# Graph network on one core: three pieces of work put elsewhere in the instruction order

### Which function is being tuned?

```python
x = layernorm(x + gat(x, src, dst))                       # 50000 nodes x 128, 12500 edges
x = layernorm(x + gin(x, edge_attr, src, dst))

def gat_layer(x, W, a, src, dst, n, concat):              # 8 heads of 64, then one of 128
    h = x @ W
    score = (h @ a[:f])[src] + (h @ a[f:])[dst]
    edge_e = exp(-leaky_relu(score, 0.2))
    rowsum = segment_sum(edge_e, src, n)
    msg = segment_sum(edge_e[:, None] * h[dst], src, n)
    h_prime = msg / (rowsum[:, None] + 1e-16)
    return elu(h_prime) if concat else h_prime

def gin(x, edge_attr, src, dst):
    x_src, x_dst = x[src], x[dst]
    sim = sum(x_src * x_dst) / (norm(x_src) * norm(x_dst))
    mask = ((sim + 1) * 0.5 >= 0.5)
    agg = segment_sum(relu(x_src + edge_attr) * mask[:, None], dst, n)
    return relu((x * (1 + eps) + agg) @ W1 + b1) @ W2 + b2
```

### What does the change do?

In layer 1 POOL issues the puts of turn t-1 before the gathers of turn t+3. In layer 2 the copy into xs_all becomes a function of its own, called for turn t-2 at the end of ScalarE's turn t. In the edge stage ScalarE squares the rows of turn t+1 within turn t, ahead of its copy of turn t's edge sums out of PSUM; VectorE's products move from the start of a turn to the end of the turn before.

```diff
--- before.py
+++ after.py
@@ -763,10 +763,10 @@
                 if not isinstance(turn, int) or turn >= 2:
                     pool.wait_ge(rows_out[w], half_use * (16 * U))
                     pool.sem_inc(g2_free, 1)
+                if not isinstance(turn, int) or turn >= 1:
+                    put_g2(turn - 1, 1 - w)
                 if not isinstance(turn, int) or turn + 3 < TURNS:
                     get_x(turn + 3, 1 - w, False)
-                if not isinstance(turn, int) or turn >= 1:
-                    put_g2(turn - 1, 1 - w)
 
             layer1(0, 0, 0)
             layer1(1, 1, 0)
@@ -1323,7 +1323,6 @@
                 last.then_inc(emsg_ready, 1)
 
             def edges(turn, k, use):
-                edge_products(turn, k, use)
                 edge_sums(turn)
                 more = not isinstance(turn, int) or turn < TURNS - 1
                 if more:
@@ -1333,10 +1332,12 @@
                 edge_messages(turn, k)
                 if more:
                     last_rows(turn + 1, 1 - k, isinstance(turn, int) and turn == 0)
+                    edge_products(turn + 1, 1 - k, use + k)
 
             equal_keys(0, 0, True)
             last_rows(0, 0, True)
             sources(0, 0)
+            edge_products(0, 0, 0)
             pipelined(dve, edges)
 
             def hin_of(n, k, e):
@@ -1834,6 +1835,8 @@
                 for j in range(U):
                     last = a.activation(x1s[:, w, j], x1s[:, w, j], ACT.Identity, bias=l2_b[:, w, j:j + 1], scale=l2_rs[:, w, j:j + 1])
                 last.then_inc(x1_ready, 1)
+
+            def keep_sources(turn, w):
                 act.wait_ge(x1_ready, turn + 1)
                 for j in range(U):
                     a.activation(xs_all[:, ds(turn * (U * D) + j * D, D)], x1s[:, w, j], ACT.Identity,
@@ -1858,6 +1861,8 @@
                 copy_agg2(3)
                 if not isinstance(turn, int) or turn > 0:
                     rstd2(turn - 1, 1 - k)
+                if not isinstance(turn, int) or turn > 1:
+                    keep_sources(turn - 2, k)
 
             def exp_h2(turn):
                 act.wait_ge(hp_ready, turn + (T + 1))
@@ -1879,20 +1884,27 @@
             exp_h2(TURNS - 1)
             norm2(TURNS - 2, 1)
             rstd2(TURNS - 1, 0)
+            keep_sources(TURNS - 2, 1)
             norm2(TURNS - 1, 0)
-
-            def edges(turn, k, use):
+            keep_sources(TURNS - 1, 0)
+
+            def square_rows(turn, k, use):
                 act.wait_ge(xsrc_ready, turn + 1)
                 a.activation(sqr[:, 1], ra[:, k], ACT.Square).then_inc(squares, 1)
                 act.wait_ge(rows_in[k], use * (16 * U) + (rows_before[2][k] + 16 * U))
                 a.activation(sqr[:, 2], rb[:, k], ACT.Square).then_inc(squares, 1)
-                if not isinstance(turn, int) or turn + 2 < TURNS:
-                    copy_slots_d(turn + 2, k)
-                    boundary(turn + 2, k)
+
+            def edges(turn, k, use):
                 act.wait_ge(sim_step, turn * 6 + 1)
                 a.activation(simt[:, 2:4], simt[:, 0:2], ACT.Ln).then_inc(norm_log, 1)
                 act.wait_ge(norm_log, turn + 1)
                 a.activation(simt[:, 2:4], simt[:, 2:4], ACT.Exp, scale=0.5).then_inc(norm_ready, 1)
+                if not isinstance(turn, int) or turn + 2 < TURNS:
+                    copy_slots_d(turn + 2, k)
+                if not isinstance(turn, int) or turn + 1 < TURNS:
+                    square_rows(turn + 1, 1 - k, use + k)
+                if not isinstance(turn, int) or turn + 2 < TURNS:
+                    boundary(turn + 2, k)
                 act.wait_ge(e_psum, turn + 1)
                 if not isinstance(turn, int) or turn >= 2:
                     act.wait_ge(e_sum_free, turn - 1)
@@ -1913,6 +1925,7 @@
             act.wait_ge(bnd_in, 16)
             boundary(0, 0)
             boundary(1, 1)
+            square_rows(0, 0, 0)
             pipelined(act, edges)
 
             def copy_hin(n):
```

### Where does the old version spend its time?

How to read it: one execution, slowest core, us unless ns; L and a number is a source line. 1 busy time by engine, 2 the same in 40 slices (tenths; PEclk the granted TensorE clock), 3 DMA queues, 4 the chain that set the end, 5 groups by cost and what they waited for, 6 DMA issues and landing times.

```text
span 2068.4 us, 35447 instructions
## 1 busy us (share of the span) xinstructions
PE 1403.5 (68%) x7829; PEld 1067.9 (52%) x7829; DVE 1475.3 (71%) x4892; ACT 1150.2 (56%) x3173; POOL 1126.5 (54%) x1057
## 2 busy tenths in 40 slices
PE   7777357777777767875555524444444479999998
PEld 3566335555555555654444413333333457777776
DVE  8788558878878878875565556666565458888887
ACT  0677236767666666763444441111111159999998
POOL 2366476666656666626777765666666443333332
PEclk9887678889888898895555556666666689999999
DMA  3577234444444444411111112222222345665553
GB/s 120 236 307 288 110 112 144 141 140 144 137 138 141 141 140 141 142 64 41 45 43 44 45 46 43 46 47 46 47 46 50 59 143 199 201 203 198 198 201 125
DMA packets 134758, 253.66 MB, mean 123 GB/s; under 512 B 30361, under 2 KB 44452, under 8 KB 131772
## 3 DMA queue, kind: packets, MB, share of 16 engines
q1 hardware_dynamic: 94668, 202.05, 28.0%
q0 software_dynamic: 40048, 51.15, 12.1%
HBM read 118.31 MB, written 129.77 MB: 120 GB/s over the span
## 4 chain that ended last, share of the span: by engine, by line
PE 30%; POOL 23%; issue 19%; DVE 13%; DMA 9%; ACT 5%; POOLq 1%; ACTq 0%; DVEq 0%; SPq 0%
PE pb L1626 8%; PE pb L1619 8%; PE pb L1599 7%; POOL xin L735 7%; POOL x_tab L799 4%; POOL same L739 4%; DMA meta_tab<-row_stage,move_idx 4%; POOL g_tab L749 3%; DVE same L1269 3%; DMA g_tab<-g2s,slots_c 2%; POOL g L789 2%; DVE ar L1271 2%; PE pb L1612 2%; DVE dots L1300 2%; POOL meta_tab L707 2%
## 5 line engine op out<-in xcount | busy, mean ns | idle before, releaser
L1599 PE MATMUL pb<-hot,same 128*128 128x128 f32 x800 | 152.6, 378 | 236.4 <-DVE hot L1322 211.3
L735 POOL DMA_INDIRECT xin<-in_x_dram,slots_a x200 | 205.0, 1025 | 182.3 <-issue 162.6
L1599 PEld LDWEIGHTS pb<-hot,same 128*128 128x128 f32 x800 | 148.1, 290 | 257.0 <-issue 257.0
L856 POOL DMA_INDIRECT agg_tab<-xt,e_rows x100 | 157.9, 1579 | 143.9 <-issue 119.9
L1899 ACT COPY xt<-pb 128x512 f32<-128x512 f32 x25 | 14.7, 586 | 319.4 <-PE pb L1599 319.4
L1626 PE MATMUL pb<-w2m,hid_room 128*128 128x128 f32 x1568 | 191.2, 275 | 0.8 <-DVE ar L1359 0.8
L1619 PE MATMUL pb<-agg,w1m 128*128 128x512 f32 x392 | 186.4, 598 | 1.4 <-ACT agg L1920 1.4
L1501 PEld LDWEIGHTS pb<-w2g,xx_t 128*128 128x128 f32 x800 | 118.2, 223 | 130.8 <-issue 122.2
L1626 PEld LDWEIGHTS pb<-w2m,hid_room 128*128 128x128 f32 x1568 | 182.9, 192 | 1.5 <-DVE ar L1359 1.0
L1501 PE MATMUL pb<-w2g,xx_t 128*128 128x130 f32 x800 | 135.3, 320 | 65.0 <-ACT xx_t L1752 63.9
L707 POOL DMA_INDIRECT meta_tab<-row_stage,move_idx x100 | 99.3, 993 | 123.2 <-DVE move_idx L1004 59.2
(11 more groups left out here) (255 smaller groups left out, 3943.2 us busy)
## 6 DMA issues: line engine op xcount, KB each, us to landing
g_tab<-same SPq DMA_DIRECT2D x23, 1105.0 KB
agg_tab<-same SPq DMA_DIRECT2D x29, 872.0 KB
ax<-in_x_dram SPq DMA_DIRECT2D x98, 256.0 KB
x_tab<-ar SPq DMA_DIRECT2D x98, 256.0 KB, 2.1
ar<-agg_tab SPq DMA_DIRECT2D x98, 256.0 KB, 2.9
out_dram<-xin SPq DMA_DIRECT2D x98, 256.0 KB, 2.4
ax<-x_tab SPq DMA_DIRECT2D x50, 256.0 KB, 2.6
ae<-x_tab SPq DMA_DIRECT2D x48, 256.0 KB, 2.7
```

What stands on the lines that cost most here:

```text
L735: gp.indirect_dma_start(out=rows[:, k, j], out_offset=None, in_=x, in_offset=bass.IndirectOffsetOnAxis(ap=slots_a[:, k, j, c:c + 1], axis= ...
L856: gp.indirect_dma_start(out=agg_tab, out_offset=bass.IndirectOffsetOnAxis(ap=e_rows[:, k, j:j + 1], axis=0), in_=e_sum[:, k, j], in_offset ...
L1599: last = te.matmul(pb[k][0:P, j * D:(j + 1) * D], same4[:, k, i, j * P:(j + 1) * P], msg2[:, 0, i, 0:D], start=(i == 0), stop=(i == U - 1))
```

### What were the times without the change?

| | |
|---|---|
| time, median of 3 runs | 2074.54 us (2070.17 to 2077.53) |
| profiled execution, its own time | 2070.39 us |
| its span | 2068.4 us |
| granted TensorE clock, mean | 0.795 |
| PE busy | 1403.5 us (68%) |
| DVE busy | 1475.3 us (71%) |
| ACT busy | 1150.2 us (56%) |
| POOL busy | 1126.5 us (54%) |
| chain that ended last | PE 30%, POOL 23%, issue 19%, DVE 13%, DMA 9%, ACT 5% |

### What happened to the run time?

Faster: a run takes 6.0% less time than it did.

The kernel after takes 1948.54 us (median of 4 runs, 1947.79 to 1952.47) against 2075.54 us of the kernel before on the same chip: a ratio of 0.9396, with a 95% interval of 0.9374 to 0.9418, or 127 us less. The range of the prediction, 1938 to 2005 us, holds it; the point, 1966 us, lies 17 us too high.

A forecast was written before the change was run, and what follows sets the result against it. The prediction took layer 1 to be bound by a ring through the puts' landing, layer 2 by POOL's issuing, and the edge stage by late squares: 2074.5 - 62 - 50 = 1962, given as 1966 us for new small waits, range 1938 to 2005.

The forecast's parts named there:

- a ring: Layer 1: puts, ScalarE's wait for their landing and its copies hold up the next gathers; puts first saves 62 us.
- VectorE at 90% busy: Layer 1 after the change: VectorE's 21.04 us of work, at the last turns' density, makes a turn of 23.4 us.
- POOL, which it put at 22.1 us: Layer 1: POOL alone would need 21.1 us for 16 issues with gaps, and about 1 us of waits.
- The step that was mis-sized: Edge stage: squares a turn earlier let sources start right behind the boundary matmul; 2.1 to 2.4 us in 24 turns, 50 us.
- POOL's eight issues: Edge stage: POOL's four adds and four gathers, about 14 us a turn, still fit in the shortened turn.
- What was forecast to do nothing: Layer 2: POOL's issuing alone sets the time, so moving a ScalarE copy gives nothing, at most 1 us at its end.
- The allowance: Whole kernel: new small waits raise the summed 1962 us to the given 1966 us.
- the other side: Layer 1: late gathers make TensorE wait some 5 us a turn beyond the gain, about 2090 us; chance of slower 0.02.

### Why was the prediction right in its direction, and where it missed?

**The main cause, layer 1.** The prediction said that the turn was a ring: POOL issues gathers of node rows and then the puts (its writes of results), ScalarE waits for the puts to land, its copies behind that free the row buffer, and only then do the next gathers begin; with the puts ahead, POOL would issue gathers while they land. The runs bear it out, and it is the larger part of the gain. ScalarE waited 67.4 us for this signal in 21 turns before and not at all after. With the puts moved alone the kernel took 2002.0 us against 2071.0 (69 us less), and the stretch of layer 1 fell from 674.7 to 606.5 us. Forecast were 62 us; the profiled execution of the whole change shows 61.8, that of the puts alone 68.2. The 61.8 is in part luck: the forecast took 2.8 us from each of 22 turns, and what fell was 3.14 us in each of 20 (26.26 to 23.12 us on average). With the puts alone the same 20 turns average 22.81 us. Why two executions of the same layer-1 code differ by 0.3 us a turn, 6 us in all, is open.

**What would bound the turn then.** The prediction took VectorE at 90% busy, as in the last turns before the change, and so 23.4 us. Over 20 turns the mean was 23.12 us, with VectorE busy 91% of the time (422.38 of 462.48 us). POOL, which it put at 22.1 us, follows: with a quarter of its issues left out the mean turn was 22.94 us and the time 1943.7 us beside 1948.5, which is within the noise. That it is VectorE's list, with the waits and the small transfer in between, that sets the turn now is read from the chain of waits and was not tested.

**The step that was mis-sized, the edge stage.** The prediction gave it 50 us, 24 turns at the lower end of its 2.1 to 2.4 us: the squares off the path, the sources (VectorE's next step) right behind the boundary matmul. It gave 57.6 us; with ScalarE's squares moved alone the stage fell from 435.3 to 378.4 us. The cause was right. The gap between the boundary matmul and the sources was 2.34 or 2.41 us in all turns but those at the ends, and closed to 0.15 us. From the first start of the sources to the last that made 53.2 us, 2.3 us in each of 23 turns (the first of the 24 took 4.5 us before and after). Another 4.4 us came behind the last start, where two groups of message matmuls remain. The wait between the two went from 6.4 to 3.2 us, and the groups themselves from 13.0 to 10.6 us together.

The clock had a small part, which the sum did not have. The granted clock of the stage rose from 0.69 to 0.73, between the levels of 1.2 and 2.4 GHz, and the message matmuls, which lie on the path, went from 152.6 to 144.8 us in total. In 17 steady turns they take 5.87 us a turn on average instead of 6.06, but VectorE's steps from the sources to the messages take 7.42 us instead of 7.28. So nearly all of the 2.3 us a turn is the closed gap. POOL's eight issues, put at about 14 us a turn, take 12.8 us (259.96 us busy in 25 turns, with gaps of 0.30), and fit under turns of 14.2 to 15.6 us.

**What was forecast to do nothing.** With ScalarE's copy into xs_all in layer 2 moved alone the ratio was 1.0007 (0.9995 to 1.0018). Layer 2 is filled by POOL's eight issues per turn: 216.65 us busy and 201 gaps of 0.30 are 277 of its 293.0 us. Moving the products in VectorE's list did nothing either: they are in the same place in its order, and the edge stage had its whole gain without that edit.

**The allowance and the other side.** 4 us were added for new small waits. One came, 2.1 us a turn (49.2 us in 23) at VectorE's row numbers in the edge stage, where it costs nothing, as the matmuls run over it. The way to the other side, gathers so late behind the puts that TensorE waits for their rows, did not come about: in layer 1 of the kernel after TensorE waits for a gather once in the whole stage, for 1.5 us. The point was 17 us high. About 8 us of that are the edge stage and 4 us the allowance. The rest is not placed for certain: the profiled executions show 117.9 us of the 127, and layer 1 gave 6 us more in the execution with the puts alone.

### What carries over to other kernels?

When an engine's list ends with a transfer that somebody must see landed, and the next thing in that list needs that somebody, the landing and everything behind it are in series with the whole list; put long issues that nobody waits for between the transfer and the wait. Read the gain as what the ring loses down to the next bound, here most likely VectorE, busy 91% of the time, not as the full 6.2 us of landing, copies and restart. Before crediting an edit, check that it changes an engine's order at all: moving the last thing of a turn's start to the end of the turn before is the same list.

### What did the runs show of the hardware?

In layer 1 POOL's semaphore instructions are given ahead of the last indirect DMAs that stand before them in its list. In the kernel after the signal of L765 stands behind the twelve gathers of a turn; the trace has it here (source L765, this turn), with the gathers around it:

```profile
L765 POOLq EVENT_SEMAPHORE  x1: 17/17/17, 605.7 to 605.7; - x1
```

```profile
600.26 1.27 POOL L735 DMA_INDIRECT xin<-in_x_dram,slots_a  x1 [2.00 <-issue]
...
604.36 1.16 POOL L735 DMA_INDIRECT xin<-in_x_dram,slots_a  x1 [0.30 <-issue]
605.82 0.94 POOL L735 DMA_INDIRECT xin<-in_x_dram,slots_a  x1 [0.30 <-issue]
...
614.83 0.99 POOL L739 DMA_INDIRECT same<-in_edge_attr_dram,slots_a  x1 [0.30 <-issue]
```

Four gathers were done and the fifth to the twelfth, eight of them, had not begun. It is eight in 21 of the 23 signals of this line; the last two come when the gathers are over. The Trainium skill, "Advanced Engine Details and Errata", section "Engine Queue Depths", gives GpSimd a queue of 8; this trace agrees, with 8 pending.

What follows for reading a kernel is that a signal given after a group of issues can come up to eight issues, here 9 us, ahead of the last of them. That is why the puts between the gathers of node rows and of edge features gained 71 us where about 50 were expected.

An indirect put took 2.43 us from its start until it had landed in one turn of the kernel before, 2.2 to 2.6 us in 18 others and 3.6 us in one. The Trainium skill, "DMA: Bandwidth & Descriptors", section "Anatomy of one DMA — SWDGE (gpsimd) path", gives a transfer issued from GpSimd about 2.0 us of fixed cost. The trace agrees in size and lies somewhat above it.

The granted clock of layer 1 rose from 0.86 to 0.94 once ScalarE's wait for the puts was gone. Before, TensorE stood idle for 4.03 us at the wait of one turn and the next eight matmuls of L1501 took 2.10 us, against 1.16 us later in that turn; the ring of that kernel did not pass through them.

In the edge stage the 32 message matmuls of a turn took 6.0 to 6.2 us before, at a granted clock of 0.61 in two groups looked at, with 9.6 us of idle time ahead of a group. After, with 7.4 to 7.7 us of idle time, they take 5.2, 6.6 and 5.8 us in rotation, at 0.72, 0.56 and 0.65. A single turn read from such a trace can be off by 0.8 us from the average of 14.8 us.
